# Convolution strips with the heads innermost, stores on ScalarE's queue, and a reordered down projection

## What was changed

- `kd` and the strips have the head index innermost, so that one strip load has 64 rows of 9216 bytes, and neighbouring weights of one head are 8 elements apart. A store writes 512-byte pieces. The zeros ahead of the kernels are stored in 8 rows.
- The stores of groups 1 to 3 are issued by ScalarE; one strip load per part and group, no longer two.
- All four kernel sums come ahead of the first convolution; 28 warm-up matmuls are left of 50.
- The convolutions of groups 0 and 1 take the high and low part of x in one matmul, as groups 2 and 3 did, into two PSUM banks; the parts are added afterwards (`conv_low`).
- x1 is no longer kept times 8; GpSimd's pass that divided it is gone.
- In the down projection eight of eleven tiles of two output blocks come before the last LoRA sums.

```diff
-        kd = nc.dram_tensor("kd", [NH, 2, KZ], F16, kind="Internal").ap()
+        kd = nc.dram_tensor("kd", [NHG * 2, KZ * HG], F16, kind="Internal").ap()
-        khl = sb("khl", [CA, NH, 2, CC], F16)
+        khl = sb("khl", [CA, NHG, 2, CC, HG], F16)
...
-        Y_BANK = (4, 5, 6, 4)
-        A_BANK = (6, 7)
+        Y_BANK = (6, 4, 6, 4)
+        A_BANK = (4, 0)
...
-        def strip_load(eng, g, part, e):
-
-            n = HG // STRIP_PARTS[g]
-            src = bass.AP(kd.tensor, ((g * HG + part * n) * 2 + e) * KZ, [[1, CHUNK], [2 * KZ, n], [1, STRIP]])
-            eng.dma_start(strips[g][e * CHUNK:(e + 1) * CHUNK, part * n:(part + 1) * n],
-                          src).then_inc(s_strip[g][part], 16)
+        def kernel_store(eng, i):
+            dst = bass.AP(kd.tensor, (i * 2 * KZ + P - 1) * HG, [[CC * HG, CA], [KZ * HG, 2], [1, CC * HG]])
+            eng.dma_start(dst, khl[:, i].rearrange("a e c h -> a e (c h)")).then_inc(s_kw[i], 16)
+
+        def strip_load(eng, g, e):
+
+            src = bass.AP(kd.tensor, (g * 2 + e) * KZ * HG, [[HG, CHUNK], [1, STRIP * HG]])
+            eng.dma_start(strips[g][e * CHUNK:(e + 1) * CHUNK].rearrange("p n h -> p (n h)"),
+                          src).then_inc(s_strip[g], 16)
...
@@ conv_add (VectorE)
-                if g < SPLIT_FROM:
-                    v.scalar_tensor_tensor(ym_h, ps[:, Y_BANK[g], :].rearrange("p (h n) -> p h n", h=HG), 1 / S_K,
-                                           mask_h, ALU.mult, ALU.mult).then_inc(s_ym, 1)
-                else:
...
+                dve.wait_ge(s_yl, g + 1)
+                v.scalar_tensor_tensor(ym_h, conv_sums(g, 0), 1 / Y_SCALE, y_low[:], ALU.mult, ALU.add).then_inc(s_ys, 1)
+                dve.wait_ge(s_ys, g + 1)
+                v.tensor_tensor(ym_h, ym_h, mask_h, ALU.mult).then_inc(s_ym, 1)
...
@@ ScalarE
             sines(3)
+            act_e.wait_ge(s_kl, 2)
+            kernel_store(s, 1)
...
             w_high(0)
+            act_e.wait_ge(s_kl, 3)
+            kernel_store(s, 2)
             kernel_high(3)
             w_high(1)
+            act_e.wait_ge(s_kl, 4)
+            kernel_store(s, 3)
...
@@ conv (TensorE)
-                        t = strips[g][:, hh, CHUNK * (o + 1):CHUNK * (o + 1) + P]
+                        t = strips[g][:, CHUNK * (o + 1):CHUNK * (o + 1) + P, hh]
...
             turn_a(0)
-            kernel_sum(2)
-            conv(0, range(HG // 2))
-            kernel_sum(3)
-            conv(0, range(HG // 2, HG))
+            for i in range(1, NHG):
+                kernel_sum(i)
+            conv(0)
             turn_a(1)
             conv(1)
+            pe.wait_ge(s_al, 4)
...
@@ down projection (TensorE)
-            for m in range(FT - 1):
+            for m in range(AHEAD):
                 pe.wait_ge(s_actl, m + 1)
                 lora_down_in(m)
-            pe.wait_ge(s_wl, len(PIECES))
-            for m in range(FT - 1):
-                down(0, m)
...
+            for k in range(2):
+                pe.wait_ge(s_af, DOWN_AFTER[k] + 1)
+                for m in range(AHEAD):
+                    if k == 0:
+                        pe.wait_ge(s_wl, split_count(FT + m * NL // WP))
+                    down(k, m)
+            for m in range(AHEAD, FT):
+                pe.wait_ge(s_actl, m + 1)
+                lora_down_in(m)
+                pe.wait_ge(s_wl, split_count(FT + m * NL // WP))
+                for k in range(2):
+                    down(k, m)
...
@@ SyncE
             for i in range(NHG - 1):
                 sp.wait_ge(s_kw[i], 16)
-                strip_load(sp, i, 0, 0)
-                strip_load(sp, i, 0, 1)
-                strip_load(sp, i, 1, 0)
-                kernel_store(i + 1)
-                strip_load(sp, i, 1, 1)
+                strip_load(sp, i, 0)
+                strip_load(sp, i, 1)
...
@@ GpSimd
-            pool.wait_ge(s_xl, NHG)
-            g.tensor_scalar(x1[:].rearrange("p h k b -> p (h k b)"), x1[:].rearrange("p h k b -> p (h k b)"), 1 / S_X, None,
-                            ALU.mult).then_inc(s_x1u, 1)
```

More of the change, by code:

```diff
@@ L49 @@
 NHG = NH // HG
-STRIP_PARTS = (2, 2, 2, 2)
 XCOL = KL * NB
@@ L55 @@
 G_SCALE = S_X * S_W
+Y_SCALE = S_K * S_X
 O_SCALE = S_ACT * S_W
@@ L102 @@
 NEARLY = 3
-SPLIT_FROM = 2
 BANKS = ((0, 1), (2, 3), (6, 7), (5, 4))
-WARM = (28, 22)
+WARM = 28
+AHEAD = 8
 DOWN_BANK = (4, 0, 1, 2, 3)
@@ L149, in build @@
         xr_h, xr_l = xr_hl[:, 0], xr_hl[:, 1]
-        strips2 = early[:, 2 * XR:2 * XR + 2 * HG * STRIP].rearrange("p (s h n) -> p s h n", s=2, h=HG)
+        strips2 = early[:, 2 * XR:2 * XR + 2 * HG * STRIP].rearrange("p (s n h) -> p s n h", s=2, h=HG)
         strips_late = ad_hl[:].rearrange("p q m e b r -> p (q m e b r)")[:, 0:HG * STRIP]
-        strips = [strips2[:, 0], strips2[:, 1], strips_late.rearrange("p (h n) -> p h n", h=HG), strips2[:, 0]]
+        strips = [strips2[:, 0], strips2[:, 1], strips_late.rearrange("p (n h) -> p n h", h=HG), strips2[:, 0]]
         act = early[:, 0:2 * FT * TOK].rearrange("p (m e n) -> p m e n", m=FT, e=2)
@@ L156, in build @@
         sg = early[:, o1:o1 + 4 * TOK].bitcast(F32).rearrange("p (s n) -> p s n", s=2)
+        kd_zeros = tf[0:2 * NHG].rearrange("p q n -> p (q n)").bitcast(F16)[:, 0:(P - 1) * HG]
         xr_raw = stage[0:CHUNK, 0:2 * XR].bitcast(F32)
@@ L220, in build @@
         K_BANK = (0, 1, 2, 3)
-        Y_BANK = (4, 5, 6, 4)
-        A_BANK = (6, 7)
+        Y_BANK = (6, 4, 6, 4)
+        A_BANK = (4, 0)
+        DOWN_AFTER = [max(m for m in range(FT) if DOWN_BANK[k] in BANKS[m % len(BANKS)]) for k in range(2)]
         T_BANK, T2_BANK = 4, 5
@@ L240, in build @@
         s_kw = [sem(f"kernel_stored{i}") for i in range(NHG)]
-        s_strip = [[sem(f"strips_in{i}_{j}") for j in range(STRIP_PARTS[i])] for i in range(NHG)]
+        s_strip = [sem(f"strips_in{i}") for i in range(NHG)]
         s_xrh, s_xrs, s_xrc = [sem(n) for n in ("xr_high", "xr_scaled", "xr_copied")]
@@ L257, in build @@
         s_t2, s_t2f, s_t2h, s_t2l = [sem(n) for n in ("t2_summed", "t2_masked", "t2_high", "t2_low")]
-        s_x1u, s_d, s_o, s_out = [sem(n) for n in ("x1_unscaled", "down_done", "out_ready", "out_stored")]
+        s_d, s_o, s_out = [sem(n) for n in ("down_done", "out_ready", "out_stored")]
         N_SMALL_DMA = 2
@@ L287, in turned_a @@
         def turned_a(i, half):
-            return ps[:, A_BANK[half], :].rearrange("p (k n) -> p k n", k=2)
+            return ps[:, A_BANK[i] + half, :].rearrange("p (k n) -> p k n", k=2)
         def a_part(e, i, half):
@@ L508, in kernel_low @@
                 dve.wait_ge(s_kh, i + 1)
-                v.scalar_tensor_tensor(khl[:, i * HG:(i + 1) * HG, 1, :],
-                                       ps[0:CA, K_BANK[i], 0:HG * CC].rearrange("a (h c) -> a h c", h=HG),
-                                       S_K, khl[:, i * HG:(i + 1) * HG, 0, :], ALU.mult, ALU.subtract).then_inc(s_kl, 1)
+                hi, lo = [khl[:, i, e].rearrange("a c h -> a (c h)") for e in range(2)]
+                v.scalar_tensor_tensor(lo, ps[0:CA, K_BANK[i], 0:HG * CC], S_K, hi, ALU.mult,
+                                       ALU.subtract).then_inc(s_kl, 1)
             def phases(i):
@@ L581, in conv_add @@
                     dve.wait_ge(s_x1, g)
-                if g < SPLIT_FROM:
-                    v.scalar_tensor_tensor(ym_h, ps[:, Y_BANK[g], :].rearrange("p (h n) -> p h n", h=HG), 1 / S_K,
-                                           mask_h, ALU.mult, ALU.mult).then_inc(s_ym, 1)
-                else:
[L586 to L590, removed]
+                dve.wait_ge(s_yl, g + 1)
+                v.scalar_tensor_tensor(ym_h, conv_sums(g, 0), 1 / Y_SCALE, y_low[:], ALU.mult, ALU.add).then_inc(s_ys, 1)
+                dve.wait_ge(s_ys, g + 1)
+                v.tensor_tensor(ym_h, ym_h, mask_h, ALU.mult).then_inc(s_ym, 1)
                 dve.wait_ge(s_ym, g + 1)
                 dve.wait_ge(s_xa[g], 16)
-                v.scalar_tensor_tensor(group_x1(g), group_x1(g), S_X, ym, ALU.mult, ALU.add).then_inc(s_x1, 1)
+                v.tensor_tensor(group_x1(g), group_x1(g), ym, ALU.add).then_inc(s_x1, 1)
             def x1_low(g):
@@ L598, in x1_low @@
                 for k in range(KL):
-                    last = v.tensor_tensor(group_xs(g, 1, k), x1[:, g * HG:(g + 1) * HG, k, :], group_xs(g, 0, k),
-                                           ALU.subtract)
+                    last = v.scalar_tensor_tensor(group_xs(g, 1, k), x1[:, g * HG:(g + 1) * HG, k, :], S_X,
+                                                  group_xs(g, 0, k), ALU.mult, ALU.subtract)
                 last.then_inc(s_xl, 1)
@@ L678, in _ @@
             v.tensor_tensor(tl[:], tf[:], th[:], ALU.subtract).then_inc(s_t2l, 1)
-            dve.wait_ge(s_x1u, 1)
             def result(k, groups, bank):
@@ L735, in kernel_high @@
                 act_e.wait_ge(s_k, i + 1)
-                s.activation(khl[:, i * HG:(i + 1) * HG, 0, :],
```

(64 more changed lines are left out.)

## What the kernel has to compute

```
x: [128, 32, 512]            # sequences, heads (= tokens of layer 2), positions
# layer 1: a state-space model as a long convolution of each head
dtA = (-exp(log_A_real) + 1j*A_imag) * exp(log_dt)[:, None]
K[h, l] = 2 Re sum_n C[h,n] (exp(dtA[h,n]) - 1) / A[h,n] * exp(dtA[h,n] l)
y = causal_conv(x, K) + x * D[:, None]        # by FFT in the reference
x = x + y * (position < length[b])
# layer 2: gated MLP with a LoRA adapter per sequence (16 adapters, rank 16)
lora(base, v, A, B) = base + 0.5 * B[idx] (A[idx] v)
gate = lora(x W_gate^T, x, A_gate, B_gate);  up = lora(x W_up^T, x, A_up, B_up)   # 512 -> 1376
act = silu(gate) * up
x = x + lora(act W_down^T, act, A_down, B_down)                                  # 1376 -> 512
```

## Baseline

| | |
|---|---|
| time, median of 3 runs | 193.12 us (192.94 to 196.54) |
| the profiled execution: its own time, span of its slowest core | 193.1 us, 191.3 us |
| spans of the 8 cores | 185.7 to 191.3 us |
| busy: TensorE (PE), VectorE (DVE), ScalarE (ACT), GpSimd (POOL) | 141.0, 109.7, 76.1, 56.2 us |
| granted TensorE clock, core by core | 0.910 to 0.946 |
| SyncE's DMA queue | 10976 packets, 20.32 MB |
| strip loads, 16 | 288 KB each |

### One profiled run, no edit

One profiled execution on the slowest core, in us unless ns is written; L12 is line 12 of the kernel. 1 busy time (PEld: TensorE's weight loads), 2 busy tenths in 40 slices (PEclk: granted clock), 3 DMA queues, 4 the chain that ended last, 5 costly groups with the idle time before them and its releaser, 6 DMA issues.

```text
span 191.3 us, 3644 instructions; the slowest of 8 cores (185.7 to 191.3 us)
## 1 busy us (share of the span) xinstructions
PE 141.0 (74%) x1543; PEld 99.8 (52%) x1543; DVE 109.7 (57%) x195; ACT 76.1 (40%) x113; POOL 56.2 (29%) x52
## 2 busy tenths in 40 slices
PE   0000355988676647998949585999999999999994
PEld 0000255988676547997415232244455774555683
DVE  3898998385587753794916664022796871204211
ACT  3348273370946413602605742098706840100000
POOL 1698563500000000000008888539890000000000
PEclk9999996696969955899999999589999999999999
DMA  4999939639397799999982666221474100002020
GB/s 73 210 356 332 302 75 210 118 69 180 69 114 180 105 215 262 200 192 219 192 268 81 188 218 179 73 59 56 134 304 128 40 0 3 0 0 111 3 81 28
DMA packets 12657, 26.92 MB, mean 141 GB/s; under 512 B 2784, under 2 KB 7648, under 8 KB 12384
## 3 DMA queue, kind: packets, MB, share of 16 engines
q1 hardware_dynamic: 10976, 20.32, 46.9%
q0 software_dynamic: 1664, 6.36, 9.8%
HBM read 22.02 MB, written 1.13 MB: 121 GB/s over the span
## 4 chain that ended last, share of the span: by engine, by line
DMA 24%; PE 18%; DVE 15%; SPq 13%; ACT 13%; issue 11%; another core or an unknown queue 5%; ACTq 0%; DVEq 0%
PE ps L1023 15%; DMA kd<-khl 12%; DMA bp<-stage 10%; SPq L1116 7%; SPq L309 4%; ACT wgu L720 3%; DVE early L666 3%; ACT wd L720 2%; DMA ints_sb<-ints 2%; DVE bp L499 1%; ACT early L822 1%; ACT ad_hl L834 1%; PE ps L1029 1%; DVE chain L401 1%
## 5 line engine op out<-in xcount | busy, mean ns | idle before, releaser
L913 PE MATMUL ps<-xs,wgu 128*128 128x512 f16 (+1 forms) x192 | 46.3, 396 | 1.4 <-issue 1.4
L1160 POOL DMA_INDIRECT stage<-ad_tab,idx x16 | 18.5, 1157 | 67.1 <-DMA bp<-stage 63.0
L913 PEld LDWEIGHTS ps<-xs,wgu 128*128 128x128 f16 (+1 forms) x192 | 19.1, 104 | 24.9 <-issue 7.5
L1023 PE MATMUL ps<-early,wd 128*128 128x512 f16 (+3 forms) x165 | 29.4, 336 | 0.0
L855 PE MATMUL ps<-bp 128*16 128x32 f32 x64 | 3.3, 217 | 26.4 <-DVE bp L505 26.4
L1023 PEld LDWEIGHTS ps<-early,wd 128*128 128x128 f16 (+1 forms) x165 | 15.9, 98 | 11.9 <-DVE wd L552 0.2
L928 PE MATMUL ps<-xs,wgu 128*128 128x128 f16 x288 | 19.9, 238 | 2.0 <-DVE xs L599 1.9
L928 PEld LDWEIGHTS ps<-xs,wgu 128*128 128x128 f16 x288 | 19.2, 108 | 3.3 <-issue 3.3
L552 DVE SCALAR_TENSOR_TENSOR wgu<-wraw,wgu 128x1024 f16<-128x1024 f32 (+1 forms) x11 | 13.4, 1217 | 12.6 <-ACT wgu L720 12.5
L720 ACT ACTIVATE wgu<-wraw 128x1024 f16<-128x1024 f32 (+1 forms) x11 | 11.6, 1054 | 19.2 <-DMA wraw<-wall 12.9
L855 PEld LDWEIGHTS ps<-bp 128*16 128x16 f32 x64 | 2.8, 113 | 26.8 <-DVE bp L505 26.7
(11 more groups left out here) (136 smaller groups left out, 239.8 us busy)
## 6 DMA issues: line engine op xcount, KB each, us to landing
wraw<-wall SPq DMA_DIRECT2D x15, 512.0 KB
early<-kd SPq DMA_DIRECT2D x12, 288.0 KB, 6.9
bp<-stage SPq DMA_DIRECT2D x20, 172.0 KB, 14.1
ad_hl<-kd SPq DMA_DIRECT2D x4, 288.0 KB, 7.9
stage<-xr SPq DMA_DIRECT2D x4, 256.0 KB, 6.6
x<-xa SPq DMA_DIRECT2D x4, 256.0 KB, 10.0
y<-xs SPq DMA_DIRECT2D x3, 256.0 KB, 2.0
wraw<-wall SPq DMA_DIRECT2D x1, 384.0 KB
```

The source lines that it names most:

```text
L913: last = mm(o, wgu[:, m % NGU, we, c:c + f], xs[:, xe, k].rearrange("p b h -> p (b h)"), start=(k == 0 and we == 0 and xe == 0), stop=False)
L1023: mm(ps[:, bank or DOWN_BANK[k], cols], wd[0:kf, we, w], act[0:kf, m, ae, cols], start=(m == 0 and we == 0 and ae == 0), stop=False)
L1160: g.indirect_dma_start(out=dst, out_offset=None, in_=tab, in_offset=bass.IndirectOffsetOnAxis(ap=idx[:, j:j + 1], axis=0), engine_sem=s_is ...
```

## On the chip

The edit saved 6.4% of the run time.

The changed kernel takes 181.95 us (median of 4 executions), the kernel before 193.03 us (median of 4); the ratio is 0.936, 95% interval 0.927 to 0.945: 6.4% faster. In some executions, whatever the kernel, cores of one die (0 to 3 or 4 to 7) are held to a lower clock (here cores 6 and 7, at 0.834, in the execution of 188.68 us), and figures that are called compared, or of cores 4 to 7, leave out the executions in which those cores are so held. The two compared take 179.86 and 180.96 us. In the profiled one (182.94 us), which is not among them, core 3 took 181.1 us, against 178.1 to 179.1 us in the other three.

A forecast was written before the change was run, and what follows sets the result against it. The prediction took TensorE, between 28 and 100 us, to be held by strips returning late from DRAM. It summed 193.1 - 9.9 (waits gone) + 1.2 (added copies and passes) = 184.4 us, and predicted 184.5 us, range 178.5 to 190.5.

The forecast's parts named there:

- main mechanism: Between 28 and 100 us, strips arrive before TensorE wants them and B rows follow forward; 5.4 + 1.7 + 2.8 = 9.9 us gained.
- the reordered down projection has nothing to fill: Down projection, 120 to 155 us: TensorE is already busy 34.99 of 35.00 us, so the reorder was given no gain.
- The charge of 1.2 us: First two groups' added ScalarE copies (0.60 us) and VectorE passes of similar length: 1.2 us charged, part falling in waits.
- The halved matmul count: Convolutions of the first two groups: fewer matmuls, left out of the sum with no size given.
- The way to slower: Convolution weights eight elements apart: 256 loads each 0.07 us longer, 18 us, ending at 202 us; slower by over 2%: 0.08.
- Unscaling x1 on GpSimd: GpSimd's pass dividing x1: nothing waited for it, so its removal was given no gain.

## Afterwards

### Why the prediction was right, and where it was wrong

The prediction was 184.5 us, with 178.5 to 190.5 us as its range; measured were 181.95 us. Its main mechanism held. That the number came so near is in part luck, as the end of this section shows.

- **Main cause of the gain: the strips come sooner.** The prediction took 5.4 + 1.7 us of TensorE's waits for strips and 2.8 us for the paired B rows (copies issued after the strips), 9.9 us in all, as gone. On the core where they were read 2.9 us of strip waits stayed, so 7.0 us went; over the eight cores the strip waits fell from between 6.2 and 8.7 us to between 0.9 and 3.4 us, while the wait for B rows had stood on three cores only (2.0 to 3.1 us). The prediction expected every strip to be there before TensorE wants it; that did not come. On that core the last group's sums came 8.8 us sooner (75.08 to 66.26 us), and the activation of the first tile 11.0 us sooner (100.09 to 89.12 us). Moving the stores to ScalarE bought an earlier start there and not a quicker store: the last one was issued at 39.08 us instead of 51.67, and landed after 9.2 us instead of 8.1. With the old layout and the old place of the stores put back, and all else kept, cores 4 to 7 took 179.3 us, against 171.5 us with the change: the strips are worth about 8 us of a core. Part of these 8 us may be gaps in TensorE's issuing (idle time in which it waits for nothing that the profile shows), 2.8 to 3.8 us on each of these cores, which appear when the strips are late again; that late strips cause them was not shown. The kernel as a whole then took 193.4 us, no faster than before; but in its profiled execution (197.6 us) the slowest core had 13 us of gaps, so the kernel's time does not price the strips.
- **Both halves are needed.** With the stores alone put behind the strips again, cores 4 to 7 took 176.6 us; with the layout alone put back, 178.3 us (172.0 to 187.6). The Trainium skill, "DMA: Bandwidth & Descriptors", section "Why small descriptors are slow (HBM only)", gives each piece a fixed cost, so that short pieces use the engines badly. The traces agree: at 50 to 60 us on core 4 the DMA engines were 0.99 busy at 187 GB/s with the old layout alone put back, and 0.95 busy at 254 GB/s with the change, with other traffic in both.
- **Wrong step: "the reordered down projection has nothing to fill".** That rested on one core, busy 34.99 of 35.00 us from 120 to 155 us. It was the slowest core, and the exception: it had lost 5.2 us in such gaps, so its activations were ready when it arrived. In the same window core 4 was busy for 27.84 us; on seven cores TensorE waited 5.7 to 7.3 us for the last activations. With only the old order of the down projection put back, cores 4 to 7 took 179.2 us instead of 171.5 us. The reorder is worth 8 us on those cores.
- **Why the time shows little of those 8 us.** With the old order put back the kernel took 182.5 us against 180.4 us, not 188, because the time is the slowest core's. Two cores lose their time in gaps between 95 and 112 us, where TensorE issues a few matmuls and then none for about 0.5 us. On core 1 it was idle for 2.3 us from 95 to 100 us; after that the granted clock was 0.50, the 1.2 GHz level, from 100 to 105 us. In the old order the wait for the activations absorbed such a loss: a core with 5.1 us of gaps had no such wait and ended at 179.3 us, like the others. In the new order TensorE has no slack behind it, and the loss lands on the end. With 15 of GpSimd's 16 gathers of the down adapter's rows taken out (15 sequences then lack that adapter's part), the gaps were gone on every core and the kernel took 172.3 us, all cores at 168.3 to 170.5 us. On that same chip, with the gathers kept and only the number of warm-up matmuls put back to 50, two cores had the gaps and the kernel took 180.9 us. So the gathers cost the time some 8 us (2 us of it on every core). They are needed for the gaps but not enough: all eight cores run them, and only two had long gaps. How they keep TensorE from issuing, by their DMA traffic or otherwise, was not found.
- **The charge of 1.2 us** for the added copies and passes was not measured by itself. The passes sit on the chain that now bounds this stretch: TensorE's wait for VectorE's splits there went from 1.9 to 2.5 us on core 5.
- **The halved matmul count** of the first two groups, left out of the sum, brought nothing to see: on core 4 at the full clock 128 matmuls of the first group took 3.65 us before, and 64 of the second take 4.07 us now, with the spaced weights.
- **The way to slower was half right.** Its fear was that weights eight elements apart hold TensorE at each of 256 loads. Weights eight elements apart do load slower, 162 ns against 97 ns, as guessed (0.07 us more). But they held TensorE only 1.2 us in the last group (4.09 against 2.87 us for 64 matmuls), by that about 5 us over four groups, not 18 us. In the Trainium skill, "SBUF — State Buffer", the section "Door 1: The DMA port swizzle" says that SBUF gives full bandwidth to consecutive accesses in one 16-byte line, and that each access that crosses to a new line pays a penalty; here each weight is 16 bytes from the next, and the measured 1.67 times agrees in direction.
- **Unscaling x1 on GpSimd** was indeed waited for by nobody: no wait for it stands in the trace of the kernel before.

The sum, on cores 4 to 7: 186 us before; 8 us from the strips and 8 us from the reorder would give 170 us, and 171.5 us are measured. (The 186 us is loose: in the profiled execution these cores stood at 188.0 to 191.3 us.) In the time, all but 2 us of the gain stays with the old order put back. The forecast was near because it counted the strips nearly right and left out the reorder, whose gain mostly does not reach the slowest core. That the second did little harm was luck: the row that it rested on came from the one core without the wait, and the gaps, which it did not foresee, ate most of what the reorder gave. Without those gaps the time would have been some 174 us, below the range (an estimate: the slowest of the other cores at 172.6 us, and 1.8 us by which the time exceeds the longest span).

### What to carry to other kernels

Read a wait on every core before calling a stage full: the slowest core, whose page is shown, may be the one without the slack that the change removes. When a change takes slack out of all cores, whatever delayed single cores and was absorbed there becomes the time; look for that next. A small transfer that others depend on should not stand behind other work in an engine's program: here the store had been ready for 10 us. And a layout that makes long pieces can be worth a slower weight load: here some 1.2 us a group paid for far earlier strips.

### What the hardware showed that was not expected

- GpSimd's gathers and TensorE's issuing are not independent. While 16 gathers run (87 to 112 us), TensorE on some cores issues three or four matmuls and then pauses, on core 3 of the changed kernel like this (timeline; in brackets the idle time before):

```profile
96.60 0.25 PE L941 MATMUL ps<-tm,bp 96*128 96x64 f16 x3 [0.58 <-issue]
97.33 0.26 PE L941 MATMUL ps<-tm,bp 96*128 96x64 f16 x3 [0.48 <-issue]
98.10 0.25 PE L941 MATMUL ps<-tm,bp 96*128 96x64 f16 x3 [0.51 <-issue]
...
109.68 0.28 PE L941 MATMUL ps<-tm,bp 96*128 96x64 f16 x2 [1.25 <-issue]
```

  The profile shows no wait for data before any of these. With one gather the gaps are absent on all eight cores; with all 16, six of the eight have few or none.
- Gaps of another kind, between 75 and 94 us and ahead of the early gate and up products, stand on every core of the two kernels with the old layout, two on each, 2.7 to 5.5 us together. With only the stores put back on SyncE's queue five cores have them (up to 3.7 us), and in the changed kernel none. They were not taken apart.
